# Second expert layer: rows scattered by slot during attention, combined in slot order and scattered to the output

**Trace summary.** The page is one execution under the profiler, slowest core; times in us unless marked ns, Lnnn a source line. Parts: engine busy times, 40 slices in busy tenths (PEclk is TensorE's granted clock), DMA queues, the critical chain, the costliest instruction groups (busy, mean ns, idle before and its releaser), DMA issues.

```text
span 341.3 us, 7398 instructions
## 1 busy us (share of the span) xinstructions
PE 247.1 (72%) x2338; PEld 183.3 (54%) x2339; DVE 212.4 (62%) x613; ACT 138.9 (41%) x329; POOL 184.3 (54%) x293
## 2 busy tenths in 40 slices
PE   0651499988905937996999999999760199988940
PEld 0650499887802624543555555554550199977840
DVE  3649356645439976764778788756638636555425
ACT  1543144332303940154667667677420034433310
POOL 1402667777714211174776877786412457777740
PEclk9999999999975985558999999999975569999985
DMA  8980111112140477773121220000310111112218
GB/s 221 398 303 1 38 48 57 49 52 48 54 138 3 128 224 239 224 226 118 54 75 41 80 95 7 5 3 3 93 31 0 24 40 49 55 53 49 54 44 240
DMA packets 32529, 31.28 MB, mean 92 GB/s; under 512 B 3121, under 2 KB 28082, under 8 KB 32498
## 3 DMA queue, kind: packets, MB, share of 16 engines
q1 hardware_dynamic: 29494, 24.82, 22.6%
q0 software_dynamic: 2944, 6.04, 6.8%
q10 hardware_dynamic: 60, 0.02, 0.0%
HBM read 18.22 MB, written 12.45 MB: 90 GB/s over the span
## 4 chain that ended last, share of the span: by engine, by line
PE 36%; DVE 21%; POOL 16%; DMA 13%; issue 9%; SPq 2%; ACT 2%; DVEq 0%; POOLq 0%; ACTq 0%
POOL y_d L431 8%; POOL arena L425 7%; PE bank L1123 5%; DVE mh L897 5%; PE bank L1129 5%; PE bank L1037 4%; PE bank L1187 4%; DMA arena<-xn_d,tok_g 4%; DMA y_d<-ys_sb,tok_s 3%; PE bank L1048 3%; PE bank L1004 3%; PE bank L1209 2%; DVE arena L779 2%; PE bank L1145 2%; DMA rows<-in_rows 2%
## 5 line engine op out<-in xcount | busy, mean ns | idle before, releaser
L626 ACT ACTIVATE arena<-bank 128x512 f32<-128x512 f32 x96 | 55.9, 600 | 32.7 <-PE bank L1145 32.6
L431 POOL DMA_INDIRECT y_d<-ys_sb,tok_s x46 | 45.4, 987 | 18.9 <-issue 11.0
L425 POOL DMA_INDIRECT arena<-xn_d,tok_g x46 | 44.6, 970 | 20.3 <-issue 12.8
L1037 PE MATMUL bank<-xsT,arena 128*128 128x128 f32 x368 | 53.5, 292 | 2.2 <-DVE arena L816 2.2
L1048 PE MATMUL bank<-experts,arena 128*128 x368 | 51.8, 285 | 0.2 <-issue 0.2
L1037 PEld LDWEIGHTS bank<-xsT,arena 128*128 128x128 f32 x368 | 48.1, 204 | 4.5 <-ACT xsT L540 2.3
L897 DVE TENSOR_REDUCE mh<-bank 128x2 f32<-128x512 f32 x64 | 42.2, 685 | 10.2 <-PE bank L1129 10.1
L1048 PEld LDWEIGHTS bank<-experts,arena 128*128 128x128 f32 x368 | 45.9, 195 | 1.8 <-issue 0.7
L492 POOL TENSOR_SCALAR_AFFINE_SELECT arena<-arena 128x512 f32<-128x512 f32 x64 | 40.2, 635 | 9.8 <-ACT arena L626 9.1
L546 ACT ACTIVATE arena<-bank,arena 128x128 f32<-128x128 f32 x92 | 28.7, 363 | 38.2 <-PE bank L1037 38.2
L1123 PE MATMUL bank<-cb 64*128 64x128 bf16 (+1 forms) x192 | 34.0, 267 | 13.2 <-DMA ks<-sp_d 6.0
(11 more groups left out here) (116 smaller groups left out, 354.4 us busy)
## 6 DMA issues: line engine op xcount, KB each, us to landing
sp_d<-spl SPq DMA_DIRECT2D x32, 192.0 KB, 3.7
experts<-in_experts SPq DMA_DIRECT2D x8, 578.0 KB, 9.2
qz<-sp_d SPq DMA_DIRECT2D x16, 192.0 KB
ks<-sp_d SPq DMA_DIRECT2D x16, 192.0 KB
xn_d<-xn SPq DMA_DIRECT2D x8, 256.0 KB, 4.2
arena<-y_d SPq DMA_DIRECT2D x8, 256.0 KB, 3.5
x<-in_x SPq DMA_DIRECT2D x4, 256.0 KB, 4.6
out<-x SPq DMA_DIRECT2D x4, 256.0 KB, 2.4
```

The lines of the kernel that those rows point to most:

```text
L425: pool.indirect_dma_start(xs_sb[:, t % RING, :], None, xn_d[:, :], bass.IndirectOffsetOnAxis(ap=tok_g[:, t:t + 1], axis=0)).then_inc(e_xs[ ...
L431: pool.indirect_dma_start(y_d[:, :], bass.IndirectOffsetOnAxis(ap=tok_s[:, t:t + 1], axis=0), ys_sb[:, t % OUT, :], None).then_inc(e_st[f] ...
L626: act.activation(pT[:, g % 2, u, :], bank[2 + u % 2][:, :], ACT.Exp, scale=SCALE).then_inc(a_e, 1)
L1037: mm = pe.matmul(bank[2 + 2 * (k % 2) + c // 2][:, (c % 2) * P:(c % 2 + 1) * P], ew[:, k % WRING, c * P:(c + 1) * P], xsT[:, k % 2, :], st ...
```

**Old kernel.**

| what | value |
|---|---|
| time, median of 3 runs | 347.61 us (342.44 to 348.46) |
| profiled execution: time, span of its records | 344.11 us, 341.3 us |
| TensorE busy | 247.1 us, 72% |
| GpSimd busy | 184.3 us, 54% |
| VectorE busy | 212.4 us, 62% |
| 46 indirect gathers (L425), 46 scatters (L431) on GpSimd | 0.970 and 0.987 us each |

**Computes.**

```python
def ffn(x):                                    # x: 2048 tokens x 128
    logits = x @ w_gate + b_gate               # 8 experts
    probs = softmax(logits)
    route_p, route_idx = max(probs), argmax(probs)
    h = relu(einsum('nd,edm->enm', x, W1) + b1[:, None, :])     # hidden 512
    y = einsum('enm,emd->end', h, W2) + b2[:, None, :]
    return y[route_idx, arange(n)] * route_p[:, None]

x = L0_attn_x                                  # 8 sequences x 256 x 128
x = x + 0.5 * ffn(layernorm(x))                # first expert layer
x = x + attn(layernorm(x))                     # 16 heads of 8, causal; xn + out inside
x = x + 0.5 * ffn(layernorm(x))                # second expert layer, same weights
```

**Change tried.** In the second layer a slot is no longer looked up by a sorted tile: each token's row is written to its slot. Routing goes by five groups of tiles (4, 4, 4, 2, 2), the first two and part of the third inside attention. Two experts share a region of `xs_d`, one growing up and one down, so that a token's slot is known without the later groups. A row holds the normalised token, the residual `x`, half the route's probability and the token's number (258 floats). `xs_d` is filled with zeros beforehand (9.6 MB, 19 transfers by SyncE, most during the first layer's loop). In the second loop SyncE loads 128 whole rows per tile, VectorE adds product, bias and residual in slot order, and GpSimd scatters the result to the output by the token's number, leaving empty slots out. In the second loop ScalarE takes three of four activations (before: two). In the first layer the products are stored in slot order by SyncE, and GpSimd gathers them by token after the loop.

```diff
+GROUPS = ((0, 4), (4, 8), (8, 12), (12, 14), (14, 16))
+PAIR_ROWS = B * T + 2 * P
+SPARE = NE // 2 * PAIR_ROWS
+ROW = 2 * D + 2
...
@@ sync
-            xn_stores(0)
-            y_loads(0)
+            xn_stores()
+            sp.wait_ge(zb_s, 1)
+            for c in range(4):
+                zero_rows(c)
+            sorted_stores()
...
+                for t in range(NS):
+                    sp.wait_ge(e_yc[0], t + 1)
+                    sp.dma_start(ysort_d[t * P:(t + 1) * P, :], ys_sb[:, t % OUT, :]).then_inc(e_st[0][t % OUT], 16)
+                    if 4 + t < nz:
+                        zero_rows(4 + t)
...
-            xn_stores(1)
-            y_loads(1)
-            ov = out.rearrange("(t p) d -> p t d", p=P)
-            for q in range(NQ):
-                sp.wait_ge(comb[1], q + 1)
-                sp.dma_start(ov[:, 4 * q:4 * q + 4, :], x[:, 4 * q:4 * q + 4, :]).then_inc(final_s, 16)
+            def row_load(t):
+                if t >= RING:
+                    sp.wait_ge(e_T[1], t - RING + 1)
+                    sp.wait_ge(e_ix, t - RING + 1)
+                    sp.wait_ge(e_yc[1], t - RING + 1)
+                r = sp.value_load(ra[0:1, t:t + 1], min_val=0, max_val=SPARE)
+                sp.dma_start(xs_sb[:, t % RING, :], xs_d[bass.ds(r, P), :]).then_inc(e_xs[1][t % RING], 16)
+            sp.wait_ge(r_te[1], 2)
+            sp.wait_ge(r_sc, 16 * NT)
+            for t in range(NS):
+                row_load(t)
@@ gpsimd
+            def dispatch(t):
+                pool.indirect_dma_start(xs_d[:, :], bass.IndirectOffsetOnAxis(ap=slot_u[:, t:t + 1], axis=0),
+                                        xx[:, t, :], None).then_inc(r_sc, 16)
...
+                for t in range(NS):
+                    pool.wait_ge(e_ix, t + 1)
+                    pool.wait_ge(e_yc[1], t + 1)
+                    pool.indirect_dma_start(out, bass.IndirectOffsetOnAxis(ap=out_row[:, t % RING:t % RING + 1], axis=0),
+                                            ys_sb[:, t % OUT, :], None, bounds_check=NOTOK - 1, oob_is_err=False
+                                            ).then_inc(e_st[1][t % OUT], 16)
+                    if t + 2 < NS:
+                        index(t + 2)
...
+            for k in range(OUT):
+                pool.wait_ge(e_st[0][k], 16 * ((NS - k + OUT - 1) // OUT))
+            y_gathers(0)
+            y_gathers(1)
+            ln_scale(1, 0)
+            y_gathers(2)
+            ln_scale(1, 1)
+            y_gathers(3, 0, 2)
+            ln_scale(1, 2)
+            y_gathers(3, 2, 4)
+            ln_scale(1, 3)
...
-            SCALE_AT = {(NG - 2, 3): 0, (NG - 1, 1): 1, (NG - 1, 3): 2}
+            SCALE_AT = {(6, 1): 0, (10, 1): 1, (14, 1): 2}
+            SEND_AT = {(10, 1): 0, (11, 1): 1, (12, 1): 2, (13, 1): 3, (14, 0): 4, (14, 2): 5, (15, 0): 6, (15, 2): 7}
@@ scalar
-                    for c in range(2):
+                    for c in range(2 + f):
@@ vector
-            for q in range(NQ):
-                combine(0, q)
+            for q in range(3):
+                combine(q)
                 ln_stats(1, q)
                 if q > 0:
                     ln_apply(1, q - 1)
             quad_rest(0)
+            quad_v(0)
+            combine(3)
+            ln_stats(1, 3)
+            quad_split3(0)
+            ln_apply(1, 2)
...
+            def group_work(g, u):
+                for i in range(2):
+                    o = g - (4 * i + 6)
+                    if (o, u) == (0, 1):
+                        ln2_stats(i)
+                    if (o, u) == (0, 2):
+                        ln2_aggr(i)
+                    if (o, u) == (0, 4):
+                        ln2_bias(i)
+                    if (o, u) == (2, 2):
+                        group_logits(i)
+                    if (o, u) == (2, 4):
+                        group_onehot(i)
+                    if (o, u) == (3, 2):
+                        group_slots(i)
+                    if (o, u) == (3, 4):
+                        group_probs(i)
...
             add_out(6)
+            ln2_stats(3)
+            ln2_aggr(3)
             normalise(7, 0)
             normalise(7, 1)
+            group_slots(2)
+            group_probs(2)
+            ln2_apply(3)
             add_out(7)
+            ln2_stats(4)
+            ln2_aggr(4)
+            group_logits(3)
+            group_onehot(3)
+            ln2_apply(4)
+            group_slots(3)
+            group_probs(3)
+            group_logits(4)
+            group_onehot(4)
+            group_slots(4)
+            group_probs(4)
+            tile_table()
             expert_tiles(1)
-            for q in range(NQ):
-                combine(1, q)
@@ vector, second expert loop
+                def base(t, i, k):
+                    dve.wait_ge(e_xs[1][k], 16 * (i + 1))
+                    need(dve, e_st[1][k % OUT], 16 * (RING // OUT * i + k // OUT))
+                    dve.scalar_tensor_tensor(ys_sb[:, k % OUT, :], ew[:, k % WRING, HID + HC:WCOLS],
+                                             xs_sb[:, k, ROW - 2:ROW - 1], xs_sb[:, k, D:2 * D], ALU.mult, ALU.add
+                                             ).then_inc(e_yb, 1)
@@ tensor
+            def group_work(g, u):
+                for i in range(2):
+                    o = g - (4 * i + 6)
+                    if (o, u) == (1, 2):
+                        pe.wait_ge(a_an, 2 * (g // 2))
+                        pair_turn(2 * i, bank[6][:, T:2 * T])
+                    if (o, u) == (2, 0):
+                        pe.wait_ge(a_mtc, min(g + 2, NG))
+                        pair_turn(2 * i + 1, bank[6][:, T:2 * T])
+                    if (o, u) == (2, 2):
+                        pe.wait_ge(g_Tc[1], 2 * i + 2)
+                        pair_logits(2 * i, bank[6][:, 0:16])
+                        pair_logits(2 * i + 1, bank[6][:, 16:32])
+                    if (o, u) == (3, 2):
+                        pe.wait_ge(a_an, 2 * (g // 2))
+                        group_ranks(i, bank[6][:, 0:32])
...
-            gate_turn(1, 0)
-            gate_turn(1, 1)
-            turn_norm(7)
-            logits(1, 0)
+            pair_turn(6, bank[2][:, 0:T])
             project(7)
-            logits(1, 1)
...
-            count_and_invert(1)
+            pair_logits(6, bank[3][:, 0:16])
+            group_ranks(3, bank[3][:, 32:48])
+            pair_turn(7, bank[2][:, T:2 * T])
+            pair_logits(7, bank[0][:, 0:16])
+            group_ranks(4, bank[0][:, 32:48])
+            all_counts(bank[2][:, 0:NE])
             expert_tiles(1)
```

More of the change, by code:

```diff
@@ L91, in constants @@
     c[:, C_SELF:C_END] = NOTOK + P * np.arange(NS) + i[:, None]
-    return c
+    e = np.arange(NE)
+    sign = np.where(e % 2 == 0, 1, -1)
+    first = e // 2 * PAIR_ROWS + np.where(e % 2 == 0, 0, PAIR_ROWS - 1)
+    k = np.zeros((P, K_END), np.float32)
+    k[:, K_SIGN:K_SIGN + 4 * NE] = np.tile(sign, 4)
+    k[:, K_SBASE:K_SBASE + 4 * NE] = np.tile(sign * first, 4)
+    k[:, K_S128:K_S128 + NE] = P * sign
+    k[:, K_ADDR:K_ADDR + NE] = first - np.where(e % 2 == 0, 0, P - 1)
+    k[:, K_TS:K_TOK] = (np.arange(NS)[:, None] * P * sign[None, :]).reshape(-1)
+    k[:, K_TOK:K_OFF] = P * np.arange(NT) + i[:, None] - NO_ID
+    k[:, K_OFF] = NO_ID
+    return np.concatenate([c, k], axis=1)
 def build(nc, x_in, wqkvo, cols_in, rows_in, w_gate, experts_in, const_in, out):
@@ L252, in build @@
         e_st = [sems(f"out_scattered{f}_", OUT) for f in range(2)]
-        y_ld = [sems(f"y_loaded{f}_", NQ) for f in range(2)]
-        comb = sems("combined", 2)
+        y_row = sems("y_tile_gathered", 4)
+        y_quad = sems("y_quad_gathered", NQ - 1)
+        k_s = sem("dispatch_const_loaded")
+        zb_s = sem("zero_source_set")
+        id_s = sem("row_ids_set")
+        z_st = sem("dispatch_rows_zeroed")
+        r_lgr = sem("route_logits_read")
+        r_rkr = sem("route_ranks_read")
+        r_cs = sem("route_group_counts")
+        r_slot = sem("route_slots")
+        r_pr = sem("route_probs")
+        r_call = sem("route_all_counts")
+        r_sc = sem("rows_dispatched")
+        e_ix = sem("out_rows_indexed")
+        e_yb = sem("out_base")
+        comb = sem("combined")
         w_nw = sem("weights_scaled")
@@ L396, in _ @@
             pool.memset(zero[:, :], 0.0).then_inc(zero_s, 1)
+            pool.memset(qz[STK - 1][:, :, :].rearrange("p g n -> p (g n)").bitcast(F32), 0.0).then_inc(zb_s, 1)
             def ln_scale(n, q):
-                tiles = slice(4 * q, 4 * q + 4)
+                tiles = slice(*GROUPS[q]) if n == 2 else slice(4 * q, 4 * q + 4)
+                w = tiles.stop - tiles.start
                 mul, add = (1.0 + RMS_EPS, RMS_EPS * LN_EPS) if n == 1 else (1.0, LN_EPS)
@@ new lines, in hot_tiles, with gathers @@
+                i1.then_inc(r_hi, 1)
+            def gathers():
+                pool.wait_ge(xn_st, 16 * NQ)
+                pool.wait_ge(notok_s, 16)
+                pool.wait_ge(r_tok, 1)
+                for t in range(NS):
```

(186 more changed lines are left out.)

338 lines of the change are left out of this document (207 added, 131 removed).

**Effect.** New time over old: 1.017, so slower.

| | before | after |
|---|---|---|
| time, median of 10 runs | 345.67 us (342.44 to 348.46) | 355.53 us (348.40 to 362.20) |
| profiled execution: time, span | 344.11 us, 341.3 us | 355.94 us, 354.1 us |
| TensorE's mean granted clock in it | 0.879 | 0.836 |

The ratio is 1.017, with a 95% interval of 1.0088 to 1.0251, so the change made the kernel slower by 0.9 to 2.5%. 11 us faster were forecast, within 325 to 347 us. Over the fourteen runs the time goes with TensorE's mean clock: 348.4 us at 0.861, 356.4 at 0.825, 364.1 at 0.797.

The account below looks back on a forecast made before the run. Bound by GpSimd in the expert loops (2.58 us per tile), TensorE where the first loop follows it (1.90), and busy TensorE, VectorE and GpSimd in attention; -10 -7 -8 +4 +10 = -11 us gave 336.5 us, within 325 to 347.

Parts of the forecast that it names:

- I take 10 us longer: Attention: routing of twelve tiles moves in, about 8 us of TensorE and 13 us of VectorE; 10 us longer.
- the sum: Whole kernel: the forecast's terms added, -10 -7 -8 +4 +10 = -11 us.
- Net about 4 us later: First layer: loop some 8 us less, then sixteen gathers of 20.6 us before attention's first split; 4 us later.
- to save 8 us with the zeros hidden: First layer's loop: 1.90 us per tile, some 8 us less, with the 9.6 MB of zeros costing nothing.
- Loop and end: Second loop at TensorE's pace, 57.5 to 48 us, about 10 less; read back, combination and store behind it, 7 less.
- one landing of 3 us: Behind the second loop: 9.9 us of read back, combination and store shrink to one scatter's landing, about 3 us.
- Routing to the first product: Last layer norm to second loop's first product: two tiles left to route, no inversion; 26.0 to 18 us, 8 less.
- The sentence on the other side: Attention's engines stall 20 us instead of 10, zeros slow the first loop by 8 more: 355 us; slower by over 2%: 0.11.
- the three gains of the sum: Second loop 10 us less, the end behind it 7 less, last layer norm to first product 8 less.

**Why the prediction was wrong.**

**The main cause.** The kernel became slower (355.5 us against 345.7) because routing inside attention cost 14 to 18 us where 10 were taken for it. With the routing of eight tiles left out of the changed kernel it took 337.3 us: 18.3 us less than the median, 13.8 less than the median of its three shortest runs (351.1). Between the 11 us forecast as gain and the 12.8 us by which the profiled span grew lie 23.8 us: 11.5 in attention, 4.7 in the first layer, 5.8 in the second loop and the end, 1.8 on the way into that loop.

**The step that failed: "I take 10 us longer" for attention.** Measured it was 21.5 us, in two parts. In groups 6 to 13 of 16, where the added work stands, it was 11.3 us, near the estimate, though the argument (8 us of TensorE work in a stage with 8 us of TensorE free) had the wrong source. TensorE's added products took 3.5 us at the upper clock; its idle time grew by 5.8 us (from 0.9 to 6.7), with 5.7 us of waits that VectorE ended; the other 2.0 us are its products at the lower clock, to which it fell from 220.7 to 224.1 us. With VectorE's routing operations left out these groups lost 6.3 of the 11.3 us, with TensorE's products and waits left out 3.1. VectorE had been idle for 31 of attention's 109 us in the kernel before, but its maxima release the next scores, so what stands between two maxima is on the path however idle the engine is.

The other 9.8 us were not in the sum at all. They fall behind those groups, on work that hardly changed (171 products against 169), because TensorE's clock had gone down to 1.2 GHz at 254.8 us: TensorE is busy 22.99 us there in place of 14.33. Over the runs the length of this stretch follows its clock: 18.4 us at 0.99 with the routing left out and the first layer put back, 19.0 at 0.94 with the routing left out, 21.0 at 0.92 and 21.8 at 0.86 with TensorE's or VectorE's part left out, 26.6 at 0.56 in the changed kernel, 27.1 at 0.50 with only GpSimd's eight scatters left out, 27.2 at 0.50 with only the first layer put back. What TensorE had done before: busy 51.2 of 57.9 us in groups 6 to 13 and 8.3 of the last 10.8 us; in the kernel before, busy 45.7 of 46.6 us, and the clock stayed at 2.4 GHz. With the routing of the eight tiles left out, groups and clock came back together, and four runs lay within 0.7 us. The Trainium skill, "TensorE: Matmul & The Clock Gate", Part 1 on the clock gate, says that the clock follows how busy TensorE has been lately; over whole groups the direction agrees with this case. Over shorter stretches the busy share does not tell the two kernels apart: in the kernel before TensorE was busy 8.6 of the 10.8 us from 236.0 us on, and its clock stayed up until 251.9 us. Which gap brought the clock down was not tried, and the time at which it fell differs from run to run: with TensorE's part left out and the groups still 8 us too long, it was up for most of the stretch (0.92, 21.0 us).

**"Net about 4 us later" for the first layer: 8.7 us.** The direction was right, and so was the wait behind the loop: from last landing to first scores it grew by 11.8 us through the sixteen gathers by token, and 12 had been taken. The term that was mis-sized is the loop. It was to save 8 us with the zeros hidden, and saved 3: a tile took 2.1 to 2.7 us, not 1.90, while the zeros were being written (DMA busy 0.75 to 0.90 of the time from 49 to 67 us, before 0.17 to 0.18), and fell back to 1.90 when they were done at about 80 us. With the first layer put back, the zeros kept and the stores in slot order gone, tiles were slower than before too (1.92 to 2.23 us from 45.9 to 54.3 us), which points to the zeros; they were not left out alone. In that kernel the first scores came at 130.7 us and not 137.4; on top of the kernel without the routing of eight tiles, putting the first layer back was worth 6.5 us (337.3 to 330.8).

**Loop and end: 17 us forecast, 11.2 measured.** The loop did follow TensorE: 46.8 us from first to last product against 54.5. The end did not shrink to one landing of 3 us; 9.4 us lie between the last product and the end of the span (before 12.9). SyncE's wait for the last scatter was over at about 348.8 us, but GpSimd's own closing instruction ran from 346.3 to 353.9 us. Before, it ran from 328.8 to 337.7 us, hidden behind the read back and the combination.

**Routing to the first product: 8 us forecast, 6.2 measured** (26.0 to 19.8). This step held.

**The sentence on the other side** (the in-order engines stall for 20 us in place of 10, the zeros hold the first loop near its old pace; 355 us, with a chance of 0.11 for more than 2% slower) is what happened in its mechanism: 21.5 us, and a loop only 3 us shorter. That its 355 us agree with the 355.5 measured is partly luck, since it did not have the 7.6 us that loop, end and routing fell short, and counted 8 us for the first loop where 5 came. With both losses taken away the kernel takes 330.8 us, 14.4 under the kernel before; the three gains of the sum had 25 (10, 7 and 8), and 17.4 of them were measured.

**What to carry to other kernels.**

Work moved off the end into a stage is not paid from an engine's idle time, but from the gaps on that stage's chain: an engine idle for more than a quarter of a stage can still be the one whose next result everything waits for, and a run of short dependent operations in its queue is then on the path in full. Where TensorE had been busy almost without a break, add to the price of new gaps what the work behind them costs at the lower clock (here 26.6 us in place of 16.8). And when the last read back is taken away, ask what else was running under it until then.

**What the runs showed of the hardware that was not expected.**

GpSimd's closing instruction ends 6.5 us after its last indirect DMA instruction (347.45 to 353.91), 5 us after that DMA had landed. Its record in the changed kernel and in the kernel before (count, duration in ns, start):

```profile
L119 POOLq DRAIN  x1: 7648/7648/7648, 346.3 to 346.3; - x1
...
L97 POOLq DRAIN  x1: 8932/8932/8932, 328.8 to 328.8; - x1
```

In the changed kernel the closing instructions of ScalarE, TensorE and VectorE took 0.91, 0.74 and 0.36 us. SyncE's waits at the end of the changed kernel (what waited, on what, us in total, times, longest):

```profile
SPq L459 <- DMA out<-ys_sb,out_row: 13.0, 1, 13.0
SPq L119 <- PEq L119: 5.3, 1, 5.3
```

The second row is this wait; the view puts it down to TensorE's queue, whose own closing record ended at 344.8 us, while that of GpSimd ends at 353.91, just ahead of the barrier. What GpSimd does in this time, and whether it would be as long without indirect DMAs, no run shows.

TensorE's clock fell with no long gap ahead of it: in the 10.8 us before 254.8 us the longest time between its products was 1.2 us, and with the first layer put back, where the clock fell at 244.1 us, it was 1.2 us too.

The time scatters with the clock: 14 runs of the changed kernel lie between 348.4 us (mean clock 0.861) and 364.1 us (0.797), while four runs without the routing of eight tiles lie between 336.8 and 337.5 us.
